# Copying the rows below a patch with two engines instead of one, in a depthwise convolution on eight cores

## The diff under test

ACT's copy of the rows below is cut to the first channel of the pair; GpSimd makes the copy of the second, with a semaphore of its own that TensorE waits for too. GpSimd makes the copies of the first two pairs ahead of its loop, and the copy of pair p + 2 at the start of turn p, before it waits for the eviction of pair p. It also waits now for its copy of the last columns before it issues the loads of the corners.

```diff
--- before.py
+++ after.py
@@ -324,6 +324,7 @@
         corner_first = [sem(f"first_corner_loaded{i}") for i in range(X_SLOTS)]
         corner_in = [sem(f"corner_loaded{i}") for i in range(X_SLOTS)]
         cleared, below_copied = [sem(f"outside_cleared{i}") for i in range(X_SLOTS)], sem("below_copied")
+        below_copied_pool = sem("below_copied_by_pool")
         ones_ready, far_cleared = sem("ones_ready"), sem("far_taps_cleared")
         beside_copied = sem("beside_copied")
         conv_done, conv_kept, conv_measured = sem("conv_done"), sem("conv_kept"), sem("conv_measured")
@@ -576,6 +577,7 @@
                 if p % BLOCK_PAIRS == 0:
                     pe.wait_ge(placed_act, PARTS // 2 + parts_by(p - 1))
                 pe.wait_ge(below_copied, p + 1)
+                pe.wait_ge(below_copied_pool, p + 1)
                 pe.wait_ge(beside_copied, p + 1)
                 pe.wait_ge(halo_in[s], HALO_LOADS * (p // X_SLOTS + 1))
                 if p < X_SLOTS:
@@ -678,9 +680,21 @@
             nc.gpsimd.affine_select(out=ident[:, :], in_=ident[:, :], compare_op=ALU.not_equal, fill=1.0, base=0,
                                     pattern=[[-1, P]], channel_multiplier=1).then_inc(ident_ready, 1)
             pool.wait_ge(ident_ready, 1)
+            def copy_below_second(p):
+                wait_cleared(pool, p)
+                pool.wait_ge(patch_in[p % X_SLOTS], 16 * (p // X_SLOTS + 1))
+                nc.gpsimd.tensor_copy(x_ring[BELOW_AT:BELOW_AT + len(TOP), p % X_SLOTS, 1, 0:DOWN],
+                                      x_ring[BASE_AT:BASE_AT + len(TOP), p % X_SLOTS, 1, GRID_ROW:]).then_inc(below_copied_pool, 1)
+                pool.wait_ge(below_copied_pool, p + 1)
+
+            for p in range(AHEAD):
+                copy_below_second(p)
             for p in range(PAIRS):
+                if p + AHEAD < PAIRS:
+                    copy_below_second(p + AHEAD)
                 pool.wait_ge(conv_kept, p + 1)
                 nc.gpsimd.tensor_copy(kept_columns(p)[:, 0], stage[:, p % STAGE_SLOTS, SENT:COLS]).then_inc(kept_copied, 1)
+                pool.wait_ge(kept_copied, p + 1)
                 if p + X_SLOTS < PAIRS:
                     load_corner_ends(pool, p + X_SLOTS, corner_in)
 
@@ -707,8 +721,8 @@
             def copy_below(p):
                 wait_cleared(act, p)
                 act.wait_ge(patch_in[p % X_SLOTS], 16 * (p // X_SLOTS + 1))
-                nc.scalar.activation(x_ring[BELOW_AT:BELOW_AT + len(TOP), p % X_SLOTS, :, 0:DOWN],
-                                     x_ring[BASE_AT:BASE_AT + len(TOP), p % X_SLOTS, :, GRID_ROW:], ACT.Copy
+                nc.scalar.activation(x_ring[BELOW_AT:BELOW_AT + len(TOP), p % X_SLOTS, 0, 0:DOWN],
+                                     x_ring[BASE_AT:BASE_AT + len(TOP), p % X_SLOTS, 0, GRID_ROW:], ACT.Copy
                                      ).then_inc(below_copied, 1)
 
             act.wait_ge(ones_ready, 1)
```

## The computation

```python
residual = x
y = conv_general_dilated(x, dw_w, window_strides=(1, 1), padding=((1, 1), (1, 1)), feature_group_count=C)   # depthwise 3x3
y = relu(batchnorm(y, bn1_scale, bn1_bias))          # mean and variance over n, h, w
q = einsum('nchw,dc->ndhw', y, proj_w) + proj_b
dist2 = sum(q * q) + sum(prototypes * prototypes) - 2.0 * einsum('ndhw,ed->nehw', q, prototypes)
weights = softmax(-abs(gamma) * dist2, axis=1)
expert_out = einsum('nchw,eoc->neohw', y, expert_w)
mixed = einsum('neohw,nehw->nohw', expert_out, weights)
out = relu(batchnorm(mixed, bn2_scale, bn2_bias) + residual)
```

## The kernel as it stood

| | before |
|---|---|
| median of 3 runs | 1233.56 us (1232.26 to 1234.61) |
| the profiled execution: time, span | 1232.41 us, 1230.6 us (slowest core; all cores 1219.9 to 1230.6) |
| PE, DVE, ACT, POOL busy | 94%, 81%, 70%, 25% |
| chain that ended last | PE 68%, DMA 19%, DVE 6%, ACT 4% |
| ACT copy of the rows below (L710) | 128 times, 2434 ns each |
| GpSimd copy of the last columns (L683) | 128 times, 502 to 738 ns on average by buffer |

### Profiler output for the unedited kernel

How to read it: one execution, slowest core, us unless ns; L and a number is a source line. 1 busy time by engine, 2 the same in 40 slices (tenths; PEclk the granted TensorE clock), 3 DMA queues, 4 the chain that set the end, 5 groups by cost and what they waited for, 6 DMA issues and landing times.

```text
span 1230.6 us, 27160 instructions; the slowest of 8 cores (1219.9 to 1230.6 us)
## 1 busy us (share of the span) xinstructions
PE 1158.7 (94%) x11076; PEld 800.7 (65%) x11076; DVE 998.9 (81%) x2056; ACT 858.4 (70%) x772; POOL 310.0 (25%) x404
## 2 busy tenths in 40 slices
PE   8989999998999999989969999999999999999868
PEld 5433444443434343434359999999999999999834
DVE  8777878787888877878847778889887789888997
ACT  5877988888888888978845555655666556655535
POOL 5323345555354343534400000000000000000066
PEclk9988999999999999999979999999999999999989
DMA  7989999999999999999976888888877667777458
GB/s 208 310 276 311 319 331 336 327 323 330 332 320 327 331 328 313 331 315 338 325 241 203 246 258 267 259 261 258 268 232 229 217 216 231 250 224 213 128 210 340
DMA packets 156979, 340.94 MB, mean 277 GB/s; under 512 B 44916, under 2 KB 105272, under 8 KB 148664
## 3 DMA queue, kind: packets, MB, share of 16 engines
q1 hardware_dynamic: 148792, 338.72, 85.1%
q0 software_dynamic: 8064, 0.50, 0.5%
HBM read 223.52 MB, written 115.61 MB: 276 GB/s over the span
## 4 chain that ended last, share of the span: by engine, by line
PE 68%; DMA 19%; DVE 6%; ACT 4%; issue 2%; SPq 1%; DVEq 0%
PE psum L617 35%; PE psum L525 21%; DMA taps_x_kept_then_mixture<-in_x 14%; PE psum L535 10%; ACT taps_x_kept_then_mixture L710 3%; DMA n_conv_then_y_then_x_own<-conv_scratch 3%; DMA n_conv_then_y_then_x_own<-conv_of_last_columns 1%; DVE taps_x_kept_then_mixture L989 1%; DVE psum L987 1%; SPq L455 1%; PE psum L555 1%; ACT n_conv_then_y_then_x_own L751 1%; DVE taps_x_kept_then_mixture L949 1%; DMA taps_x_kept_then_mixture<-conv_scratch 1%; PE psum L637 0%
## 5 line engine op out<-in xcount | busy, mean ns | idle before, releaser
L617 PE MATMUL psum<-xperts_projection_linear,n_conv_then_y_then_x_own 128*128 128x196 f32 x3072 | 511.8, 329 | 3.9 <-ACT n_conv_then_y_then_x_own L751 3.8
L617 PEld LDWEIGHTS psum<-xperts_projection_linear,n_conv_then_y_then_x_own 128*128 128x128 f32 x3072 | 509.1, 190 | 6.5 <-ACT n_conv_then_y_then_x_own L751 6.2
L525 PE MATMUL psum<-taps_x_kept_then_mixture 128*32 128x392 f32 (+2 forms) x4608 | 380.8, 473 | 36.6 <-ACT taps_x_kept_then_mixture L710 26.7
L710 ACT ACTIVATE taps_x_kept_then_mixture<-taps_x_kept_then_mixture 16x2688 f32<-16x2688 f32 x128 | 311.5, 2434 | 47.2 <-DMA taps_x_kept_then_mixture<-in_x 46.9
L525 PEld LDWEIGHTS psum<-taps_x_kept_then_mixture 128*32 128x32 f32 x4608 | 178.9, 111 | 240.2 <-issue 227.7
L833 DVE COPY taps_x_kept_then_mixture<-taps_x_kept_then_mixture 32x2688 f32<-32x2688 f32 x128 | 203.0, 1586 | 100.0 <-DMA taps_x_kept_then_mixture<-in_x 98.8
L875 DVE BATCH_NORM_STATS2 ept_and_stats_then_x_own<-n_conv_then_y_then_x_own 128x6 f32<-128x392 f32 x512 | 252.4, 556 | 17.2 <-ACT n_conv_then_y_then_x_own L732 13.8
L751 ACT ACTIVATE n_conv_then_y_then_x_own<-n_conv_then_y_then_x_own,affine 128x1024 f32<-128x1024 f32 x192 | 226.7, 1227 | 7.3 <-DMA n_conv_then_y_then_x_own<-conv_scratch 4.7
L732 ACT ACTIVATE n_conv_then_y_then_x_own<-psum 128x1568 f32<-128x1568 f32 x128 | 188.5, 1473 | 32.9 <-PE psum L535 29.7
L535 PE MATMUL psum<-taps_x_kept_then_mixture,and_projection_and_shift 32*32 32x392 f32 (+1 forms) x2048 | 193.4, 448 | 0.0
L693 POOL TENSOR_TENSOR ept_and_stats_then_x_own<-ept_and_stats_then_x_own,affine 128x1568 f32<-128x1568 f32 (+2 forms) x5 | 14.1, 2846 | 556.4 <-DVE and_projection_and_shift L976 556.4
(11 more groups left out here) (128 smaller groups left out, 557.5 us busy)
## 6 DMA issues: line engine op xcount, KB each, us to landing
taps_x_kept_then_mixture<-in_x SPq DMA_DIRECT2D x128, 784.0 KB, 10.7
conv_scratch<-n_conv_then_y_then_x_own SPq DMA_DIRECT2D x128, 672.0 KB, 10.4
n_conv_then_y_then_x_own<-conv_scratch SPq DMA_DIRECT2D x32, 560.0 KB, 5.8
n_conv_then_y_then_x_own<-conv_scratch SPq DMA_DIRECT2D x15, 784.0 KB, 5.9
n_conv_then_y_then_x_own<-conv_of_last_columns SPq DMA_DIRECT2D x52, 224.0 KB, 3.5
out<-taps_x_kept_then_mixture SPq DMA_DIRECT2D x14, 784.0 KB, 4.9
conv_of_last_columns<-taps_x_kept_then_mixture SPq DMA_DIRECT2D x29, 336.0 KB, 6.9
ept_and_stats_then_x_own<-in_x_own SPq DMA_DIRECT2D x7, 784.0 KB, 7.7
```

Of the source, the lines that this page charges most:

```text
L525: nc.tensor.matmul(psum[p % 2][h * POS + a * EDGE:h * POS + (a + 1) * EDGE, j * BANK + first:j * BANK + end], taps_at[:, block % 2, 2 * (p ...
L617: done = nc.tensor.matmul(unit_psum(u)[:, t, 0:COLUMNS], y_of(u)[:, g, t * P:(t + 1) * P], weights[:, g, :], start=g == 0, stop=g == G - 1)
L710: nc.scalar.activation(x_ring[BELOW_AT:BELOW_AT + len(TOP), p % X_SLOTS, :, 0:DOWN], x_ring[BASE_AT:BASE_AT + len(TOP), p % X_SLOTS, :, GR ...
```

## Measured

Run time went up by 0.7%.

| | before | changed |
|---|---|---|
| median of 6 runs | 1234.88 us | 1243.49 us |
| profiled execution: time, span of the slowest core | 1232.41 us, 1230.6 us | 1239.63 us, 1237.8 us |
| busy: PE, DVE, ACT, POOL | 94%, 81%, 70%, 25% | 94%, 82%, 58%, 44% |

The changed kernel takes 1.007 times as long as the one before (95% interval 1.0046 to 1.0095): 8.6 us slower by the medians.

The account below looks back on a forecast made before the run. The prediction took the DMA engines and TensorE, both nearly full, to bound the first stage. Of about +18 us over 23 late-patch waits it kept +5 us, giving 1238.5 us, range 1228 to 1254 us.

Parts of the forecast that it names:

- the +5 us: First stage: the quarter to a third kept of about +18 us of delay summed over 23 late-patch waits.
- the sum: First stage: 0.8 us later at each of 23 late-patch waits, about +18 us, of which +5 us is kept.
- What bounds the stage: First stage, to near 600 us: DMA engines (share 0.99) and TensorE (144.65 us busy of 150) are nearly full.
- GpSimd's copy and VectorE's copy run one after the other: At a late patch: both copies, released together, take 1.55 + 1.7 = 3.25 us from landing, against 2.43 us.
- This costs 0.8 us at each late patch: First stage: TensorE starts 0.8 us later at each of 23 late-patch waits, about +18 us in sum, mostly given back.
- GpSimd's sum of 4.75 us a pair: GpSimd per pair: 3.25 + 0.4 + 1.1 us; if stalls hit every pair it sets the pace, about +10 us or more.
- The other side: First stage: GpSimd copies during ACT's eviction, TensorE regains about 6 of 24.6 us, kernel 1228 us; chance of faster 0.22.
- step 3: First stage: 0.8 us lost at each of 23 late-patch waits, about +18 us, a quarter to a third kept: +5 us.

## Afterwards

### Why the range held the time and the mechanism was another

The main cause: the 8 to 9 us (1.007 times the time before) are lost once, at the start. GpSimd's copy of pair 0, the first pair of channels, stood in its program behind clears, the corner loads of pairs 2 and 3 and the identity matrix. It ran at 21.47 us, though ACT's half of the same copy ran at 8.56 us, and the first convolution began at 23.23 us instead of 13.91 us. With GpSimd's copies of pairs 0 and 1 alone, and all else as before, the kernel took 1.0072 times as long as before (1.0052 to 1.0092). With GpSimd making all copies but those two, it took 1.0002 times as long (0.9991 to 1.0013). With GpSimd making all of them, but the first two moved up in its program ahead of the corner loads, 0.9988 times (0.9967 to 1.001).

The prediction was slower, 1238.5 us in a range of 1228 to 1254 us, and the time was 1243.49 us. The range and the direction held. The reason behind them was mostly wrong: the +5 us came from a cost all through the stage that no run shows, and the loss that was measured comes from the start, which the sum leaves out. So the agreement is in good part luck. Step by step:

1. *What bounds the stage: DMA and TensorE, both nearly full.* This held from 150 us on: the DMA share stayed 0.98 to 1.00 and TensorE's busy time 141 to 142 us of 150. It is the likely reason why a late start stays late. While TensorE waited, the four slots of the ring were full and no further load could be issued: the fifth patch was requested at 30.32 us instead of 20.98 us, and the DMA share of the first 30 us fell from 0.72 to 0.48, which is 7.2 us of DMA time (0.24 of 30 us). A stage in which the DMA engines have next to no idle time can't win that back. But between 30 and 150 us their share was 0.93 before and 0.91 in the changed kernel, so there they had some, and still nothing was regained: the lag was 9.3 us at pair 0 and 9.1 us at pair 64 (at pair 127 it was 5.0 us in the one execution profiled, and 7.3 us with the copies of pairs 0 and 1 alone moved to GpSimd). That the DMA engines set the pace is read from their share; no run here changed their load, and why the lag lasts stays argued, not shown.

2. *GpSimd's copy and VectorE's copy run one after the other.* This held in kind. GpSimd's copy took 1.29 us alone and 2.67 us beside VectorE's of 1.55 us. The Trainium skill says this in "SBUF — State Buffer", section "SBUF: two separate sides": the two engines share a pair of ports under an exclusive lock when VectorE runs in a two-port mode, which a float32 copy within SBUF triggers, and whichever starts first keeps it for its whole instruction. The copies in the trace agree in both directions (the last section has the other one). The size was off: the copy was estimated at 1.7 us, by columns from one of 224 columns in 0.37 us with 0.1 us fixed. It took 1.29 us, which with the 0.37 us makes 0.82 ns a column (0.92 us / 1120) and 0.19 us fixed, an estimate that takes the number of partitions (16 and 128) to be of no account. So the copy is ready 2.71 us after a late patch, one that the engines already wait for (it begins 0.04 us behind VectorE's and takes 2.67 us), not 3.25 us, and is 0.3 us later than ACT's 2.43 us, not 0.8 us.

3. *This costs 0.8 us at each late patch, +18 us, of which a quarter to a third stays: +5 us.* This is the step that failed, the term that made up the forecast. It measured nothing beyond the noise: with the change in force from pair 2 on, the ratio was 1.0002, and its interval, 0.9991 to 1.0013, has no room for +5 us (1.004). The 24.6 us that TensorE waited for ACT's copy were taken as a price of the copy. They were not, and read as a wait for the patch. When the second channel's copy was left out altogether, TensorE waited 24.4 us, behind VectorE's copy, and the kernel took 0.9993 times as long (0.997 to 1.0016). What makes the patch late is open; the full DMA engines are the likely cause.

4. *GpSimd's sum of 4.75 us a pair, about a period, may set the pace.* It did not. GpSimd was busy 125 to 128 us of 150, at a period of 4.67 us (294.0 us from pair 64 to pair 127) 3.9 to 4.0 us a pair: only 65 of its 128 copies were held up by VectorE's, and the copy is shorter than estimated.

5. *The other side: GpSimd starts while ACT still evicts, TensorE regains 6 us, 1228 us.* This fell for the same reason as step 3. ACT's copy, 1.1 us shorter and with nothing in the second half's place, gained nothing beyond the noise.

6. *What the prediction left out.* It took the stage in its steady state only. The diff puts GpSimd's first two copies behind everything that GpSimd does at the start, and the trace of the kernel before shows those instructions, running to 21.40 us, where TensorE had begun its first convolution at 13.91 us. The last of them, in the kernel before:

```profile
19.15 1.47 POOL L359 DMA_DIRECT2D taps_x_kept_then_mixture<-in_x_last_col  x1
20.66 0.21 POOL L676 MEMSET identity<- 128x128 f32 x1
21.11 0.29 POOL L678 TENSOR_SCALAR_AFFINE_SELECT identity<-identity 128x128 f32<-128x128 f32 x1 [0.24 <-POOL identity L676]
```

   Read there, the first convolution would have been put at 21.40 us plus the prediction's own 1.7 us for the copy (1.29 us as measured) and a few tenths for the signal: between 23 and 24 us, a loss of 9 to 10 us, before anything was said about contention.

### What to carry to other kernels

When work moves to another engine, place its first instance in that engine's program at the start, not only in the loop: here GpSimd took its instructions in the order of its program, and two copies of 128 behind clears and corner loads cost 0.7% while the other 126 cost nothing that could be measured (1.0002, 0.9991 to 1.0013). A wait named after a short copy that follows a load can be a wait for the load, as it was here; before pricing the copy, ask which other copy would end last if this one took no time. Don't count on time lost at the start being made up: here it stayed lost, in a stage whose DMA share was 0.98 to 1.00 for most of its length.

### What the runs showed of the hardware

GpSimd and VectorE also hold each other up the other way round. The changed kernel near 34 us:

```profile
33.76 1.29 POOL L686 COPY taps_x_kept_then_mixture<-taps_x_kept_then_mixture 16x1344 f32<-16x1344 f32 x1
...
34.14 2.33 DVE L847 COPY taps_x_kept_then_mixture<-taps_x_kept_then_mixture 32x2688 f32<-32x2688 f32 x1
```

Here GpSimd began first and kept its 1.29 us, and VectorE's copy took 2.33 us instead of 1.55 us: it ended at 36.47 us, 1.42 us after GpSimd's at 35.05 us. Between these two copies the one that began first was served first, in either order, and a copy by GpSimd can lengthen one by VectorE that was on schedule. GpSimd's clears hold VectorE up too, and there the order of the records does not tell who goes first: at the start VectorE's copy is recorded from 8.63 us and the clear from 8.66 us, yet the clear took its 2.71 us and VectorE's copy 4.15 us instead of 1.55 us. The next clear, behind that copy, took 1.79 us instead of the 0.52 us of an equal one at 5.94 us. With GpSimd's copy in the clear's place VectorE's took 1.55 us.

The corner loads that GpSimd issues, of 0.5 to 3 KB, landed a median of 6.3 to 7.9 us after their issue between 300 and 320 us of the changed kernel, and of 6.4 to 7.4 us in the kernel before. In the changed kernel they stand behind the new copy and behind a wait for the copy of the last columns, and TensorE waits for them 9.3 us over 12 waits, where the kernel before shows no such wait. That this cost no time is seen with ACT making the copies of pairs 0 and 1: TensorE waited 11.0 us for corner loads there, and the kernel took 1.0002 times as long as before.
